# A two-layer graph network on one core: part of GpSimd's row gathers moved to the queues of SyncE and ScalarE, with the loads, sums and clears around them rearranged

## What was changed

1. In 24 chunks per layer (k = 15, 23, ..., 199) GpSimd leaves out the last of its eight gathers. SyncE loads those 128 source numbers into SBUF, reads them into registers eight at a time, and issues 128 DMAs of one row each into a buffer of its own, `landed`; ScalarE copies the two halves of it into the ring.
2. In 24 other chunks (k = 11, 19, ..., 195) the gather of slot 6 fetches 64 rows. The other 64 are issued by ScalarE as one-row DMAs, eight per step over eight steps, into `landed_half`, and then copied to the ring by ScalarE.
3. The loads of segment flags and edge attributes move from SyncE's queue to ScalarE's, at the end of ScalarE's step.
4. In layer one TensorE turns the new scores (lag 2) before it turns the maxima and makes the factor products (lag 3), not after; VectorE computes the destination scores (lag 1) first, behind the window sums.
5. Between the layers, `x + b2` is computed by GpSimd ahead of the node update into `hs`, and both accumulators are cleared by ScalarE at the end of it, instead of one by GpSimd and one by VectorE.
6. At the end of layer two the two accumulators are no longer added by GpSimd and VectorE: TensorE turns them with two matmuls each into the same PSUM bank.

Lags, waits and counts are adapted to this. `HW` is 64, `QR` is 8.

```diff
@@ -27,6 +27,10 @@
 HEAD = 2 * UNROLL
 NZ = 8
 BLK = -(-T // P)
+AIDED = [k for k in range(2 * NZ - 1, NCH - 2, NZ)]
+HW = P // 2
+SHARED = [k for k in range(NZ + 3, NCH - 2, NZ)]
+QR = HW // NZ
 
 
...
@@ -51,10 +55,10 @@
     return not isinstance(m, int) or count > 0
 
 
-def run_steps(eng, lags, step):
+def run_steps(eng, lags, step, ahead=0):
 
     total = NCH + lags
-    loops = (NCH - HEAD) // UNROLL
+    loops = (NCH - HEAD - ahead) // UNROLL
     for s in range(HEAD):
         step(s // UNROLL, s % UNROLL)
...
@@ -392,43 +412,44 @@
             sp.wait_ge(s_negd, 16)
             sp.dma_start(cont[:, :], negd[HALF:HALF + 1].rearrange("(a b) -> a b", b=1).to_broadcast([P, 1])).then_inc(s_cont, 16)
 
...
-            run_steps(sp, 0, lambda m, u: load_flags(layers[0], m, u))
-
+            def list_rows(L, i):
+
+                first = HALF + AIDED[0] * CH + 3 * P
+                sp.dma_start(src_row[:, :],
+                             src[ds(i * (NZ * CH) + first, P)].rearrange("(a e) -> a e", a=1)).then_inc(s_row_list, 16)
+
+            def fetch_rows(L, tab, w, i):
+
+                sp.wait_ge(s_row_list, (L["aided_so_far"] + i) * 16 + 16)
+                for half, done in enumerate(("rows_low", "rows_high")):
+                    if not isinstance(i, int):
+                        sp.wait_ge(s_rows_kept, 2 * (L["aided_so_far"] + i) + half - 1)
+                    apart(sp)
+                    for lo in range(half * HW, (half + 1) * HW, 8):
+                        _, at_ = nc.values_load_multi_w_load_instructions(
+                            src_row[0:1, lo:lo + 8], engines=[sp.engine], min_val=0, max_val=N - 1,
+                            skip_runtime_bounds_check_because="src holds node numbers")
+                        for p in range(8):
+                            sp.dma_start(landed[lo + p:lo + p + 1, 0:w], tab[ds(at_[p], 1), :]).then_inc(L[done], 16)
+
+            def help_gather(L, tab, w):
+
+                list_rows(L, 0)
+                fetch_rows(L, tab, w, 0)
+                with sp.Fori(1, len(AIDED)) as i:
+                    list_rows(L, i)
+                    fetch_rows(L, tab, w, i)
+
+            sp.wait_ge(s_xtd, 32)
+            help_gather(layers[0], xtab, XW)
 
             with sp.Fori(0, NG) as g:
...
...
                 sp.wait_ge(layers[0]["h_ready"], g + 1)
                 sp.dma_start(htab[ds(g * (GT * P), GT * P), :].rearrange("(t p) c -> p t c", p=P),
...
-                        left = E - HALF - k * CH if h and isinstance(m, int) else CH
-                        whole, rest = min(max(left, 0), CH) // P, min(max(left, 0), CH) % P
-                        if whole:
-                            sp.dma_start(by_half[:, 0:whole, h, :], edge_attr[ds(h * HALF + k * CH, whole * P), :].rearrange(
-                                "(i p) c -> p i c", p=P)).then_inc(s_edge_loaded[s4], 16)
-                        if rest:
-                            sp.dma_start(by_half[0:rest, whole, h, :], edge_attr[E - rest:E, :]).then_inc(s_edge_loaded[s4], 16)
-
-            sp.wait_ge(s_sdst_edge, NCH * SPC)
-            run_steps(sp, 0, load_edges)
-
+            sp.wait_ge(layers[0]["h_stored"], 16 * NG)
+            help_gather(layers[1], htab, D)
 
...
@@ -462,9 +483,10 @@
                 for k in range(first, last):
                     if k >= NZ:
                         g.wait_ge(freed, k - NZ + 1)
-                    for s in whole_slots(k // UNROLL, k):
-                        g.indirect_dma_start(zz[k % NZ][:, s, 0:w], None, tab[:, :],
-                                             bass.IndirectOffsetOnAxis(ap=srcT[:, k * SPC + s:k * SPC + s + 1], axis=0)
+                    for s in whole_slots(k // UNROLL, k)[:SPC - aided(k)]:
+                        rows_ = min(E - (HALF + k * CH + s // 2 * P), P) if s % 2 else HW if s == SPC - 2 and k in SHARED else P
+                        g.indirect_dma_start(zz[k % NZ][0:rows_, s, 0:w], None, tab[:, :],
+                                             bass.IndirectOffsetOnAxis(ap=srcT[0:rows_, k * SPC + s:k * SPC + s + 1], axis=0)
                                              ).then_inc(L[f"z_loaded_{k % NZ}"], 16)
 
...
             L = layers[0]
-            g.wait_ge(L["join_done"], 1)
+            g.wait_ge(s_x, 32)
+            g.wait_ge(s_w, 160)
+            for t in range(NG):
+                g.tensor_tensor(hs[:, t * GT:(t + 1) * GT, :], xs[:, t * GT:(t + 1) * GT, :],
+                                b2b[:, :].unsqueeze(1).to_broadcast([P, GT, D]), ALU.add).then_inc(s_root, 1)
+            g.wait_ge(L["merged_0"], 1)
             merge(L, 1, D + 1)
             for t in range(NG):
                 if t >= 2:
                     g.wait_ge(L["centred"], t - 1)
-                g.tensor_tensor(v3(summed[t % 2]), xs[:, t * GT:(t + 1) * GT, :], b2b[:, :].unsqueeze(1).to_broadcast([P, GT, D]),
-                                ALU.add).then_inc(L["sum_ready"], 1)
-                g.wait_ge(L["sum_ready"], 2 * t + 1)
+                g.wait_ge(s_root, t + 1)
                 g.wait_ge(L["xn_ready"], t + 1)
-                g.tensor_tensor(summed[t % 2], summed[t % 2], share[t % 2], ALU.add).then_inc(L["sum_ready"], 1)
+                g.tensor_tensor(v3(summed[t % 2]), hs[:, t * GT:(t + 1) * GT, :], v3(share[t % 2]), ALU.add).then_inc(L["sum_ready"], 1)
                 merge(L, t + 2, D + 1)
 
-            g.wait_ge(L["merged"], NG - 1)
-            g.wait_ge(L["merged_0"], 1)
-            g.memset(acc[1][:, :], 0.0).then_inc(L["rows_done"], 1)
             g.wait_ge(L["h_stored"], 16 * NG)
             gather(layers[1], 0, NCH, htab, z1, D, s_sum_h_eh)
 
 
             L = layers[1]
-            g.wait_ge(L["join_done"], 1)
-            merge(L, 1, P)
             for t in range(NG + 2):
                 q, f = t - 1, t - 2
...
 
+            def load_flags(L, m, u, lag):
+                k, s4, n4, _, _ = lagged(m, u, lag)
+                if live(m, k):
+                    if late(m, n4):
+                        act.wait_ge(L["max_done"], k - 3)
+                    for h in range(2):
+                        part = negd[ds(h * HALF + k * CH, CH)].rearrange("(a e) -> a e", a=1)
+                        act.dma_start(neg[s4][h * D:(h + 1) * D, 0:CH], part.to_broadcast([D, CH])).then_inc(L[f"neg_loaded_{s4}"], 16)
+
+            def load_edges(m, u, lag):
...
+            def keep_rows(L, m, u, zz, w, freed):
+
+                for lag, half, done in ((-2, 0, "rows_low"), (1, 1, "rows_high")):
+                    k, _, _, _, _ = lagged(m, u, lag)
+                    if (u - lag) % NZ == NZ - 1 and (not isinstance(m, int) or aided(k)):
+                        i = m - 1 if half == 0 else m - 2
+                        act.wait_ge(L[done], (i + 1) * (16 * HW))
+                        act.wait_ge(freed, k - NZ + 1)
+                        act.activation(zz[NZ - 1][half * HW:(half + 1) * HW, SPC - 1, 0:w], landed[half * HW:(half + 1) * HW, 0:w],
+                                       ACT.Copy).then_inc(s_rows_kept, 1)
+
+            def list_half(L, k):
+
+                act.dma_start(src_half[:, :], src[ds(k * CH + 3 * P + HW, HW)].rearrange("(a e) -> a e", a=1)).then_inc(s_half_list, 16)
+
+            def keep_half(L, m, u, zz, w, freed):
+
+                k, _, _, _, _ = lagged(m, u, 1)
+                if (u - 1) % NZ == 3 and (not isinstance(m, int) or k in SHARED):
+                    act.wait_ge(L["half_rows"], m * (16 * HW))
+                    act.wait_ge(freed, k - NZ + 1)
+                    act.activation(zz[3][HW:P, SPC - 2, 0:w], landed_half[HW:P, 0:w], ACT.Copy).then_inc(s_half_kept, 1)
+
+            def fetch_half(L, m, u, tab, w):
+
+                j = (u - 4) % NZ
+                k, _, _, _, _ = lagged(m, u, j - 7)
+                if not isinstance(m, int) or k in SHARED:
+                    i = m if u >= 4 else m - 1
+                    if j == 0:
+                        act.wait_ge(s_half_list, (L["shared_so_far"] + i) * 16 + 16)
+                        if late(m, i):
+                            act.wait_ge(s_half_kept, L["shared_so_far"] + i)
+                    apart(act)
+                    _, at_ = nc.values_load_multi_w_load_instructions(
+                        src_half[0:1, j * QR:(j + 1) * QR], engines=[act.engine], min_val=0, max_val=N - 1,
+                        skip_runtime_bounds_check_because="src holds node numbers")
+                    for p in range(QR):
+                        row = HW + j * QR + p
+                        act.dma_start(landed_half[row:row + 1, 0:w], tab[ds(at_[p], 1), :]).then_inc(L["half_rows"], 16)
+                    if j == NZ - 1 and (not isinstance(m, int) or k + NZ in SHARED):
+                        list_half(L, k + NZ)
+
             def step0(m, u):
                 L = layers[0]
+                keep_rows(L, m, u, z0, XW, L["sum_done"])
+                keep_half(L, m, u, z0, XW, L["sum_done"])
```

(145 more changed lines are left out.)

## The program it belongs to

```python
# layer one (x: 6250 x 64)
h_trans = x @ W_att.T + b_att
e = leaky_relu((s_src[src] + s_dst[dst] + bias(edge_type)) * scaling, 0.2)
exp_e = exp(e - segment_max(e, dst)[dst])
alpha = exp_e / (segment_sum(exp_e, dst)[dst] + 1e-9)
h_neigh = segment_sum((x @ W1.T + b1)[src] * alpha[:, None], dst)
x1 = layernorm(x + leaky_relu(x + h_neigh + (x * h_neigh) @ W2.T + b2, 0.2))
# layer two
h = x1 @ W_fc.T
eh = edge_attr @ W_fcr.T                                  # 206250 x 64
alpha = segment_softmax(eh, dst)
agg = segment_sum(alpha * (h[src] + eh), dst)
out = layernorm(x1 + relu(where(deg > 0, agg + h @ loop_W, h)))
```

## Where the time went without the edit

| | |
|---|---|
| median of 3 runs | 4248.73 us (4246.27 to 4251.81) |
| profiled execution | 4249.79 us, span 4247.4 us |
| GpSimd busy | 3132.7 us (74%) |
| TensorE busy | 3039.4 us (72%), weight loads 2712.3 us |
| VectorE busy | 2450.9 us (58%) |
| ScalarE busy | 603.3 us (14%) |
| chain that ended last | GpSimd 68%, issue 23%, VectorE 5% |
| DMA share of the 16 engines | software queue 15.0%, hardware queue 10.9% |

### Profiler output for the unedited kernel

One profiled execution on the slowest core, in us unless ns is written; L12 is line 12 of the kernel. 1 busy time (PEld: TensorE's weight loads), 2 busy tenths in 40 slices (PEclk: granted clock), 3 DMA queues, 4 the chain that ended last, 5 costly groups with the idle time before them and its releaser, 6 DMA issues.

```text
span 4247.4 us, 61532 instructions
## 1 busy us (share of the span) xinstructions
PE 3039.4 (72%) x15384; PEld 2712.3 (64%) x15385; DVE 2450.9 (58%) x5314; ACT 603.3 (14%) x1495; POOL 3132.7 (74%) x3299
## 2 busy tenths in 40 slices
PE   3776666666666666666778877877777887887874
PEld 3665665665665666566667666666666666676763
DVE  6665555555555555555665555555555555555555
ACT  1110000000000000000121111111111111111111
POOL 6777777777777777777467777777777777777775
PEclk9999999999999999999976666667666666666665
DMA  5222222222222222222033333333333323333221
GB/s 144 44 42 42 41 41 41 42 42 40 42 41 41 41 41 42 40 42 42 14 74 67 66 68 64 67 66 65 68 65 67 68 64 68 66 66 68 65 62 23
DMA packets 402751, 232.30 MB, mean 55 GB/s; under 512 B 291875, under 2 KB 349956, under 8 KB 402053
## 3 DMA queue, kind: packets, MB, share of 16 engines
q0 software_dynamic: 103168, 107.44, 15.0%
q1 hardware_dynamic: 296374, 119.24, 10.9%
q10 hardware_dynamic: 2766, 1.78, 0.2%
HBM read 222.88 MB, written 5.30 MB: 54 GB/s over the span
## 4 chain that ended last, share of the span: by engine, by line
POOL 68%; issue 23%; DVE 5%; PE 1%; DVEq 1%; DMA 1%; ACT 0%; SPq 0%; ACTq 0%; POOLq 0%
POOL zring L466 67%; DVEq L328 1%; DVE ps L994 1%; DVE arena L996 1%; PE ps L717 0%; PE ps L776 0%; DVE arena L1276 0%; DVE ps L1086 0%; DMA wl<-in_L_gnn_W_att_b_dram 0%; DMA negd<-arena 0%; DVE small L1159 0%; DVE arena L1091 0%; PE ps L881 0%; DMA hh<-in_edge_type_dram 0%; DVE small L1158 0%
## 5 line engine op out<-in xcount | busy, mean ns | idle before, releaser
L466 POOL DMA_INDIRECT zring<-htab,srcT x1612 | 1524.5, 946 | 511.2 <-issue 491.0
L466 POOL DMA_INDIRECT zring<-xtab,srcT x1548 | 1470.8, 950 | 471.8 <-issue 471.2
L717 PE MATMUL ps<-arena,big 128*128 128x32 f32 x3232 | 616.3, 359 | 232.2 <-issue 117.5
L717 PEld LDWEIGHTS ps<-arena,big 128*128 128x128 f32 x3232 | 594.2, 284 | 271.5 <-issue 271.5
L717 PE MATMUL ps<-arena,zring 128*65 128x32 f32 x3232 | 395.5, 297 | 366.7 <-issue 220.8
L717 PEld LDWEIGHTS ps<-arena,zring 128*65 128x65 f32 x3232 | 370.9, 229 | 423.6 <-issue 423.6
L737 PE MATMUL ps<-ident,arena 128*128 128x2 f32 x1616 | 377.2, 355 | 302.1 <-DVE arena L996 302.1
L737 PEld LDWEIGHTS ps<-ident,arena 128*128 128x128 f32 x1616 | 360.0, 328 | 329.1 <-DVE arena L996 301.3
L994 DVE TENSOR_TENSOR_SCAN ps<-neg,arena,ps 128x512 f32<-128x512 bf16 x402 | 517.6, 1288 | 59.3 <-issue 30.7
L996 DVE TENSOR_TENSOR_SCAN arena<-neg,ps 128x512 f32<-128x512 bf16 x404 | 493.0, 1220 | 13.9
L701 PEld LDWEIGHTS ps<-drop,pick 128*128 128x128 f32 x1616 | 372.4, 300 | 174.9 <-issue 174.9
(11 more groups left out here) (177 smaller groups left out, 2764.1 us busy)
## 6 DMA issues: line engine op xcount, KB each, us to landing
neg<-negd SPq DMA_DIRECT2D x808, 64.0 KB, 2.6
big<-in_edge_attr_dram SPq DMA_DIRECT2D x202, 128.0 KB
zring<-htab,srcT POOLq DMA_INDIRECT x1612, 2.5
arena<-in_edge_attr_dram SPq DMA_DIRECT2D x200, 128.0 KB, 2.7
zring<-xtab,srcT POOLq DMA_INDIRECT x1548, 2.5
big<-sdd SPq DMA_DIRECT2D x1, 3136.0 KB, 11.8
htab<-hh SPq DMA_DIRECT2D x7, 224.0 KB, 2.4
big<-in_x_dram SPq DMA_DIRECT2D x1, 1372.0 KB
```

What stands on the lines that cost most here:

```text
L466: g.indirect_dma_start(zz[k % NZ][:, s, 0:w], None, tab[:, :], bass.IndirectOffsetOnAxis(ap=srcT[:, k * SPC + s:k * SPC + s + 1], axis=0)) ...
L717: last = pe.matmul(bank(5 + s % 2, 0, NW)[0:rows_, :], lhs[b][:, s, 0:rows_], oh[s2][:, s, 0:NW], start=s < 2, stop=s >= SPC - 2)
```

## Measured

Change in run time: +5.4%.

The changed kernel takes 4476.7 us (median of 4 runs, 4471.72 to 4483.75) against 4247.93 us before: a ratio of 1.0538, 95% interval 1.052 to 1.0557. It is slower by 5.4%.

What follows compares the result with a forecast made beforehand. GpSimd was taken to bound both edge stages; savings of 60, 12 and 13 us sum to 85 us, 4164 us if GpSimd stayed the bound. With layer one gaining little or nothing, the forecast was 4185 us, range 4145 to 4340.

Steps and rivals of the forecast that it cites:

- The ring: Layer one, ScalarE and TensorE: the rest of ScalarE's step, about 5.6 us, plus additions becomes a closed loop of about 10 us.
- additions: ScalarE's queue, each step: eight one-row transfers, eight register loads and two flag loads, 4 to 4.5 us at 0.25 to 0.3 us an issue.
- the prediction's other savings: Outside layer one's loop: layer two keeps its part of the gather savings, and lighter code saves 13 us.
- The case for slower: ScalarE's queue: issues cost 0.53 us, layer-one steps nearly 12 us, total about 4500 us, or 4300 if partly; slower given 0.39.
- Half-tall gathers: GpSimd, both layers: 48 gathers become half as tall, saving between nothing and 45 us, taken as 12 us.
- The whole gathers: GpSimd, both layers: 24 whole gathers fewer per layer, 48 x 1.25 = 60 us saved.
- The lighter code between the layers and at the end: Accumulator clearing off GpSimd and VectorE ends a 5.43 us memset; with lighter sums there and at the end, 13 us saved.
- SyncE's part: SyncE's queue: 128 one-row transfers per eight chunks, at 0.24 us an issue, stay inside 78 us.

## Afterwards

### Why the prediction was wrong

**The main cause.** ScalarE issues eight one-row DMAs at the end of every step, 5.5 us of queue time with the flag loads and the registers, and in layer one these stand in series with the other 5.4 us of its step, the activations and 4.5 us of waiting for TensorE's products, because TensorE's new order puts the turning of the scores that ScalarE has just spread ahead of the products that ScalarE waits for. That ring takes 10.92 us, 11.25 us with the copies, where GpSimd needs 9.84 us a chunk. Each of three edits opens it: without ScalarE's rows the kernel took 4179.1 us, with TensorE's old order 4180.9 us, with the rows issued inside the wait for TensorE 4178.1 us, against 4476.7 us.

**The ring was foreseen, its length was mis-sized.** The prediction said that layer one becomes a closed loop of ScalarE and TensorE, and put it at about 10 us with additions of 4 to 4.5 us. The additions measured 5.5 us: 1.13 for the flags, 1.21 for eight registers, 3.07 for the rows, 0.38 us a row and not 0.25 to 0.3. (Its 4 to 4.5 us leave 0.8 to 0.9 us for the registers.) That term of the sum is the step that failed, and it weighs much: once the ring is the longest, 202 steps make 20 us of each 0.1 us. The rest of the ring was right: 5.6 us foreseen, 5.4 us measured. The copies added 0.3 us a step, which the sum did not have. What it took for the price of a row was one DMA with a fixed address; the new ones get theirs from a register. Instructions of the row fetches, durations min/median/max in ns, from the changed kernel's view of that line:

```profile
L644 ACTq FUSED_REGOPS  x3072: 37/37/47, 92.2 to 4344.1; - x192
L644 ACTq MOVE landed_half<-xtab x1536: 29/29/41, 92.2 to 2250.2; - x192
L644 ACTq DMA_DIRECT2D landed_half<-xtab x1536: 217/217/532, 92.3 to 2250.3; - x192
```

The first line counts both layers, so each DMA has one register operation. The DMA itself is 0.22 us; the register operation, a move and the gaps make 0.38 us of it. The Trainium skill, "PSUM — Partial Sum Buffer", section "Engine vs sequencer instructions", calls ScalarE's queue a strict FIFO; the trace agrees, with 5.51 us in which its datapath stood idle behind issues.

With a ring of 10 us layer one would have kept the 10.0 us a chunk that it had before, and the prediction's other savings give 4200 us; its 4185 us grant layer one 15 us for which it has no term.

**The case for slower came near the time by luck, with a wrong price.** It put 0.53 us on each issue, a step of nearly 12 us and 4500 us in all. An issue cost 0.38 us and a step 11.25 us. A step of nearly 12 us, say 11.9, is 1.9 us over the 10.0 us of before, in 202 steps 384 us, and with the prediction's other savings of 49 us that makes about 4580 us, not 4500. So the nearness to the measured 4476.7 us is luck. And nothing was foreseen for the engines being further behind when the gathers of layer one ended: the stretch to the first gather of layer two grew by 27.6 us. Up to VectorE's scaling of `accA` that ends the layer it grew from 29.7 to 62.8 us.

**Half-tall gathers save next to nothing.** They were to bring 12 us, at most 45; but 45 us is all the busy time of 48 gathers, and half of it is 23 us. All 1,524 gathers from the table of layer one, 24 of them with 64 rows, have this spread in the changed kernel (min/median/max, ns):

```profile
L488 POOL DMA_INDIRECT zring<-xtab,srcT x1524: 899/944/1248, 104.2 to 2272.8; - x191
```

None is near half of 944 ns. A whole gather and, behind it, one with 64 rows:

```profile
1400.38 0.94 POOL L488 DMA_INDIRECT zring<-xtab,srcT  x1 [0.30 <-issue]
1401.62 0.90 POOL L488 DMA_INDIRECT zring<-xtab,srcT  x1 [0.30 <-issue]
```

The 24 of layer one, told apart by their place in the order, took 899 to 907 ns: 0.04 us less than whole ones, 2 us for all 48. And with all rows fetched by GpSimd in those tiles the kernel takes 4179.1 us, with half of them issued by ScalarE in its wait 4178.1 us, intervals that overlap. The Trainium skill, "DMA: Bandwidth & Descriptors", section "Anatomy of one DMA — SWDGE (gpsimd) path", has descriptor generation as small, with many descriptors emitted before their cost shows; the nearly equal durations fit that.

**The whole gathers were priced right in their sum.** 48 of them at 1.25 us were to bring 60 us, 30 in each layer. With ScalarE's rows left out, GpSimd's last gather of layer one starts 37.0 us earlier than before, and layer two's stretch from first to last gather is 26.2 us shorter: 63.2 us. That layer one gained 7 us more than its 24 gathers and layer two 4 us less was not foreseen.

**The lighter code between the layers and at the end was put too high.** 13 us were expected. Without ScalarE's rows the stretch between the gathers of the two layers went from 111.4 to 107.6 us and the tail by 2.5 us: 6.3 us. The memset of 5.43 us had been on the path, by way of VectorE. Beside it, in the kernel before, a VectorE instruction that takes 0.17 us in the next group of tiles took 6.10 us, and ScalarE waited for it:

```profile
2128.29 6.10 DVE L1159 TENSOR_SCALAR small<-small 128x7 f32<-128x7 f32 x1
2128.94 5.43 POOL L499 MEMSET accB<- 128x6400 f32 x1
2134.43 0.21 ACT L593 ACTIVATE small<-small 128x7 f32<-128x7 f32 x1 [7.79 <-DVE small L1159]
```

But the change puts GpSimd's sums `x + b2` right behind its last gather of layer one, where VectorE still has chunks to finish, and there the same shows. With ScalarE's rows left out:

```profile
2007.16 7.63 POOL L510 TENSOR_TENSOR hh<-xs,b2b 128x448 f32<-128x448 f32 x7
2007.63 7.18 DVE L1119 SCALAR_TENSOR_TENSOR bndM<-arena,bnd,bndM 128x1 f32<-128x1 f32 x1
```

That instruction takes 0.21 us in other steps. From VectorE's scaling of `accA` to the first gather of layer two the time fell from 81.7 to 76.2 us; from the last gather of layer one to that scaling it grew from 29.7 to 31.3 us. No run puts these sums elsewhere, so what they cost is open.

**SyncE's part fitted, at twice the price.** The prediction counted 0.24 us a row. SyncE issues one in 0.49 us, registers included (39 in 19.32 us), so 128 take 63 us of the 79 us that GpSimd leaves it, and no wait of an engine in the changed kernel is put down to its rows.

### What to carry to other kernels

Work that is moved to an idle queue must be placed in the wait that made it idle: the same eight DMA issues cost about 299 us behind the last activation of a step and nothing measurable ahead of it. Before adding to a queue, follow one item round all engines in program order and add up the ring; if it comes near the time of the engine that sets the pace, price each issue with its register work, and take the range from both sides of the limit. Look for a fixed cost before making an instruction smaller. And look at what VectorE does while a long GpSimd instruction runs, before moving that instruction.

### What the runs showed of the hardware

A GpSimd indirect DMA of 64 rows takes 0.90 us, one of 128 rows 0.94 us. A one-row DMA with its address from a register takes 0.38 us of ScalarE's queue, the DMA itself 0.22 us on either queue.

While GpSimd ran a memset of 5.43 us or seven sums of 7.63 us, a short VectorE instruction beside them lasted until they ended, 6.10 us and 7.18 us instead of about 0.2 us.

The granted clock in layer one was 1.00 in the profiled executions of the kernel before and of the one with TensorE's old order, and 0.50 (the level of 1.2 GHz) in those of the three kernels with the new order, yet layer one's products lasted as long: the turning of the scores has a mean of 438 ns before and 441 ns in the changed kernel. The order does not decide the level: over whole executions the changed kernel had a mean granted clock of 0.62 three times and 0.877 once, and the kernel before, in seven executions beside the experiments, 0.58 five times and 0.83 twice. The time did not hang on it: the changed kernel took 4471.7 us at 0.877 and 4475.5 to 4483.8 us at 0.62. What decides the level, and why these products did not follow it, stays open.
